# Edge counts of a graph layer made in spans of 50 destination nodes, and the order of the first stage around them

**Trace summary.** One profiled execution on the slowest core, in us unless ns is written; L12 is line 12 of the kernel. 1 busy time (PEld: TensorE's weight loads), 2 busy tenths in 40 slices (PEclk: granted clock), 3 DMA queues, 4 the chain that ended last, 5 costly groups with the idle time before them and its releaser, 6 DMA issues. The chain is left out here.

```text
span 1776.8 us, 24632 instructions
## 1 busy us (share of the span) xinstructions
PE 1583.6 (89%) x7931; PEld 1321.7 (74%) x7932; DVE 701.3 (39%) x1301; ACT 432.8 (24%) x675; POOL 447.3 (25%) x543
## 2 busy tenths in 40 slices
PE   1999999699999998999999999599991499979996
PEld 0676676477778886777778778499981499979995
DVE  6756655110004232000353566455535443353411
ACT  2112121110003121000210211145452044554421
POOL 4000000011111784322332100133414123342322
PEclk9999999899999999999999999899995599989998
DMA  3233323642336446433442310122223366686334
GB/s 123 97 97 106 108 81 95 185 154 98 101 130 214 189 158 183 161 126 139 142 171 93 115 54 35 54 87 112 113 105 131 128 186 168 184 259 168 86 72 82
DMA packets 62884, 226.03 MB, mean 127 GB/s; under 512 B 17403, under 2 KB 18171, under 8 KB 60663
## 3 DMA queue, kind: packets, MB, share of 16 engines
q1 hardware_dynamic: 44832, 159.43, 25.7%
q0 software_dynamic: 9888, 35.67, 8.5%
q10 hardware_dynamic: 8116, 30.29, 5.3%
HBM read 148.40 MB, written 76.98 MB: 127 GB/s over the span
## 5 line engine op out<-in xcount | busy, mean ns | idle before, releaser
L804 PE MATMUL dense_own<-wh,dense_xt 128*125 128x512 f32 x480 | 192.3, 401 | 1.6 <-DVE dense_xt L724 1.6
L805 PE MATMUL dense_own<-wl,dense_xt 128*125 128x512 f32 x480 | 189.8, 395 | 0.0
L806 PE MATMUL dense_own<-wh,dense_xt 128*125 128x512 f32 x480 | 189.6, 395 | 0.0
L319 DVE TENSOR_TENSOR dense_y<-dense_own,dense_mean 125x512 f32<-125x512 f32 x40 | 26.0, 686 | 333.1 <-PE dense_own L366 306.6
L364 PE MATMUL dense_own<-wh,dense_xt 128*125 128x512 f32 x320 | 129.4, 404 | 13.8 <-DMA dense_xt<-xt 11.5
L1354 PE MATMUL neigh_counted<-graph_hot_src,graph_hot_dst 128*125 128x416 f16 (+1 forms) x612 | 123.4, 357 | 13.9 <-DVE graph_hot_src L1296 13.9
L365 PE MATMUL dense_own<-wl,dense_xt 128*125 128x512 f32 x320 | 127.8, 400 | 0.0
L366 PE MATMUL dense_own<-wh,dense_xt 128*125 128x512 f32 x320 | 127.8, 399 | 0.0
L1354 PEld LDWEIGHTS neigh_counted<-graph_hot_src,graph_hot_dst 128*125 128x125 f16 x612 | 76.9, 140 | 59.7 <-DVE graph_hot_src L1296 41.3
L1296 DVE TENSOR_SCALAR graph_hot_src<-graph_node,graph_src 128x1250 f16<-128x1250 f16 x204 | 116.6, 572 | 0.0
L1775 PE MATMUL att_acc<-gh,att_ph 125*125 125x342 f32 x300 | 99.7, 332 | 14.0 <-DVE att_pl L1712 14.0
(11 more groups left out here) (315 smaller groups left out, 3478.0 us busy)
## 6 DMA issues: line engine op xcount, KB each, us to landing
dense_xt<-xt SPq DMA_DIRECT2D x20, 1000.0 KB, 5.1
expert_up_raw<-in_gate_up_t SPq DMA_DIRECT2D x16, 1056.0 KB, 5.1
xt<-neigh_xt SPq DMA_DIRECT2D x10, 1000.0 KB, 10.2
xt<-dense_xt SPq DMA_DIRECT2D x10, 1000.0 KB, 9.2
dense_x<-x SPq DMA_DIRECT2D x20, 500.0 KB
dense_raw<-in_w_self ACTq DMA_DIRECT2D x16, 512.0 KB, 6.7
expert_down_raw<-in_down_t SPq DMA_DIRECT2D x16, 512.0 KB, 10.4
counts_by_dst<-graph_by_dst SPq DMA_DIRECT2D x10, 610.4 KB
```

The lines of the kernel that those rows point to most:

```text
L804: pe.matmul(d.own[u][j][0:P, :], d.xt[u][:, 0, k, :], d.wh[:, k, cols], start=k == 0, stop=False)
L805: pe.matmul(d.own[u][j][0:P, :], d.xt[u][:, 0, k, :], d.wl[:, k, cols], start=False, stop=False)
L806: return pe.matmul(d.own[u][j][0:P, :], d.xt[u][:, 1, k, :], d.wh[:, k, cols], start=False, stop=k == K - 1)
```

**Timings so far.**

- median of 3 runs: 1773.61 us (1772.5 to 1776.26)
- profiled execution: 1778.42 us, span 1776.8 us
- PE busy: 1583.6 us (89% of the span)
- DVE busy: 701.3 us (39%)
- L1354, count matmuls (PE): x612, 123.4 us, 357 ns each
- L1296, one-hot of sources (DVE): x204, 116.6 us, 572 ns each
- L1382, L1383, L1384, products (PE): x160 each, 64.8, 63.2 and 63.2 us
- granted TensorE clock, mean: 0.953

**Task.**

```python
def _sage_layer(h, edge_src, edge_dst, deg_inv, W_self, W_neigh, b):
    msg = h[edge_src]
    agg = jax.ops.segment_sum(msg, edge_dst, num_segments=h.shape[0])
    mean = agg * deg_inv[:, None]
    return h @ W_self + mean @ W_neigh + b
deg = jax.ops.segment_sum(jnp.ones_like(edge_dst, dtype=x.dtype), edge_dst, num_segments=N)
deg_inv = 1.0 / jnp.maximum(deg, 1.0)
h = jax.nn.relu(_sage_layer(x, edge_src, edge_dst, deg_inv, W_self0, W_neigh0, b0))
out = _sage_layer(h, edge_src, edge_dst, deg_inv, W_self1, W_neigh1, b1)
```

**Change tried.** The two blocks become one, without barriers ahead of the count and ahead of the dense stages. The count runs over 25 spans of 50 destination nodes. A column of a span stands for (destination in the span, source tile), 50 x 10 = 500 columns, and the other side is the source's number within its tile, 125 columns; so an edge tile needs one matmul of 500 columns into one bank. Counting starts at any edge tile and goes on in steps of four. Two PSUM banks take turns, and the one-hots lie in a ring of 16. The count comes out by source; the transposes give the form by destination. The first two spans are counted ahead of the first products; the others are spread between the products, and VectorE interleaves its work likewise. VectorE, not GpSimd, makes the low part of the weights. The first four weight slices of the next stage are requested in the last tile, and the next stage waits for stored tiles by semaphores. `deg_inv` stays in SBUF.

```diff
+CHUNKS = 168
+STEP = 4
+RING = 16
+COLUMNS = CHUNKS + STEP
...
+CLOSE = 8
+WINDOW = 50
+WINDOWS = N // WINDOW
+WQ = WINDOW * T
+WINDOW_SLOT = [0, 1, 0, 1, 2]
...
+    PARTS = {0: [(0, 0, 0, WINDOW)], 1: [(0, WINDOW, 0, WINDOW)], 2: [(0, 2 * WINDOW, 0, WINDOW // 2), (1, 0, WINDOW // 2, WINDOW // 2)],
+             3: [(1, WINDOW // 2, 0, WINDOW)], 4: [(1, WINDOW // 2 + WINDOW, 0, WINDOW)]}
...
+        hot_row = local("hot_row", [128, RING, WQ], F16)
+        hot_column = local("hot_column", [128, RING, P + 3], F16)
...
+        x = [Map(nc, at + row_nine, name)(f"x{u}", [P, D]) for u, at in enumerate((GL_AT, GH_AT))]
...
+            def rstd_of(t, u):
                 pool.wait_ge(moments_ready, t + 1)
-                pool.tensor_tensor(rstd[u][:, :], moments[u][:, 1:2], eps[:, :], ALU.add).then_inc(var_eps, 1)
+                pool.tensor_tensor(rstd[u][:, :], moments[u][:, 1:2], const.eps[:, :], ALU.add).then_inc(var_eps, 1)
                 pool.wait_ge(var_eps, t + 1)
...
-                if fixed(t) and t == 1:
-
-                    for k in range(K):
-                        pool.wait_ge(w_high, k + 1)
-                        pool.tensor_tensor(wl[:, k, :], graph.raw[:, k, :], wh[:, k, :].bitcast(F32), ALU.subtract).then_inc(w_low, 1)
-                    degree(0, 0)
...
+            def evict(v, q):
+                act.wait_ge(counted_ready, q * 5 + (v + 1))
+                for n, (u, d0, at, dn) in enumerate(PARTS[v]):
+                    if (v, n) in ((0, 0), (2, 1)) and not (fixed(q) and q == 0):
+                        act.wait_ge(src_stored[u], 16 * q)
+                        act.wait_ge(round_ready, 6 * q - (3 if u == 0 else 0))
+                    ins = act.activation(by_src[u][:, :, d0:d0 + dn],
+                                         counted[v % 2][0:P, at * T:(at + dn) * T].rearrange("b (d a) -> b a d", a=T), ACT.Copy)
+                    ins.then_inc(by_src_ready, 1)
...
+                act.activation(by_dst[:, k0 * P:(k0 + kn) * P], count_turned[(u + r) % 2][0:P, 0:kn * P],
+                               ACT.Copy, accum_out=deg_parts[u][:, r:r + 1]).then_inc(by_dst_ready, 1)
...
+                        for n in range(const.SLOTS):
+                            const.load_slice(act, next_w, n)
...
+            def rows_in(v, w):
+                dve.tensor_scalar(row_in[WINDOW_SLOT[v]][:, :], row_no[:, :], base[:, bass.ds(w, 1)], None,
+                                  ALU.subtract).then_inc(row_in_ready, 1)
+            def hots(v, q):
+                w = q * 5 + v
+                begin, end = window_of(dve, v, q)
+                dve.wait_ge(row_in_ready, w + 1)
+                rows_of = row_in[WINDOW_SLOT[v]]
+                with dve.Fori(begin, end, STEP) as c:
+                    for h in range(STEP):
+                        slot = dve.snap((dve.snap(done) & (RING - STEP)) + h)
+                        dve.wait_ge(hot_free, dve.snap(done) + (h + 1))
+                        dve.tensor_scalar(hot_column[:, bass.ds(slot, 1), 0:P].rearrange("p o n -> p (o n)"), iota[:, 0:P],
+                                          column_no[:, bass.ds(c + h, 1)], None, ALU.is_equal)
+                        dve.tensor_scalar(hot_row[:, bass.ds(slot, 1), :].rearrange("p o n -> p (o n)"), iota[:, :],
+                                          rows_of[:, bass.ds(c + h, 1)], None, ALU.is_equal).then_inc(hot_ready, 1)
+                    dve.reg_add(done, done, STEP)
+                if not fixed(w) or w + 1 < WINDOWS:
+                    rows_in((v + 1) % 5, w + 1)
...
+                more = not fixed(t) or t + 1 < T
+                ahead = not fixed(t) or t + 2 < T
+                if u == 1:
+                    hots(4, q)
+                elif not (fixed(t) and t == 0):
+                    hots(1, q)
                 low(t, 0)
+                if more:
+                    turn(t + 1, 1 - u)
+                if u == 0:
+                    hots(2, q)
+                if ahead:
+                    stats_of(t + 2, u, q + 1)
+                if u == 0:
+                    hots(3, q)
+                elif more:
+                    hots(0, q + 1)
                 low(t, 1)
...
+                if ahead:
+                    apply(t + 2, u)
...
+            stats_of(0, 0, 0)
+            dve.wait_ge(packed_up, 1)
+            dve.tensor_copy(bounds[:, :], counted[1][0:1, 0:WINDOWS]).then_inc(bounds_ready, 1)
+            need(n[0])
+            dve.wait_ge(bounds_ready, 1)
+            rows_in(0, 0)
+            hots(0, 0)
+            apply(0, 0)
+            stats_of(1, 1, 0)
+            hots(1, 0)
+            turn(0, 0)
+            apply(1, 1)
+            for k in range(K):
+                split(k)
...
+            def count(v, q):
+                begin, end = window_of(pe, v, q)
+                bank = counted[v % 2]
+                if not (fixed(q) and q == 0 and v < 2):
+                    pe.wait_ge(by_src_ready, 6 * q + [0, -1, 1, 2, 4][v])
+                pe.matmul(bank[:, 0:WQ], zeros[:, :], iota[:, :], start=True, stop=False)
+                with pe.Fori(begin, end, STEP) as c:
+                    for h in range(STEP):
+                        slot = pe.snap((pe.snap(done) & (RING - STEP)) + h)
                         pe.wait_ge(hot_ready, pe.snap(done) + (h + 1))
...
+                        pe.matmul(bank[0:P, 0:WQ], hot_column[:, bass.ds(slot, 1), 0:P].rearrange("p o n -> p (o n)"),
+                                  hot_row[:, bass.ds(slot, 1), :].rearrange("p o n -> p (o n)"),
+                                  start=False, stop=False).then_inc(hot_free, 1)
+                    pe.reg_add(done, done, STEP)
+                pe.matmul(bank[:, 0:CLOSE], zeros[:, :], iota[:, 0:CLOSE], start=False, stop=True).then_inc(counted_ready, 1)
...
+                before = not (fixed(t) and t == 0)
+                more = not fixed(t) or t + 1 < T
+                round_before = lambda r: round_of(t - 1, 1 - u, q + (u - 1), r)
+                if not before:
+                    products(t, u, 0)
+                    turn(t + 1, 1)
+                    products(t, u, 1)
+                    count(2, q)
+                elif u == 0:
+                    count(0, q)
+                    round_before(0)
+                    products(t, u, 0)
+                    turn(t + 1, 1)
+                    count(1, q)
+                    round_before(1)
+                    products(t, u, 1)
+                    round_before(2)
+                    count(2, q)
+                else:
+                    count(3, q)
+                    products(t, u, 0)
+                    if more:
+                        turn(t + 1, 0)
+                    round_before(0)
+                    count(4, q)
+                    round_before(1)
+                    products(t, u, 1)
+                    round_before(2)
...
+            pe.wait_ge(bounds_ready, 1)
+            count(0, 0)
             turn(0, 0)
+            count(1, 0)
             tiles(pe, step)
+            for r in range(3):
+                round_of(T - 1, 1, T // 2 - 1, r)
+    def stored_rows(eng):
+        for u in range(2):
+            eng.wait_ge(xt_stored[u], 16 * (T // 2))
+    def stored_counts(eng):
+        for u in range(2):
+            eng.wait_ge(src_stored[u], 16 * (T // 2))
+        eng.wait_ge(dst_stored, 16 * T)
...
-    graph = GraphBuffers(nc)
-    prepare_phase(nc, "prepare", graph, edges_dst_chunks, edges_src_cols, edges_dst_cols, w_neigh0)
-    count_project_phase(nc, "neigh0", graph, x, xt0, wh, wl, gh, gl, counts_by_src, counts_by_dst, deg_inv,
-                        (counts, counts_by_src, counts_loaded[0][0]))
-    dense_phase(nc, wh, wl, gh, gl, counts, scores, counts_loaded, xt0, xt1, counts_by_src, deg_inv, x, h0, x1, x2,
+    const = Consts(nc)
+    stored_rows, stored_counts = count_project_phase(
+        nc, "neigh0", const, edges_dst_chunks, edges_src_cols, edges_dst_cols, w_neigh0, w_self0, x, xt0, wh, wl, gh, gl,
+        counts_by_src, counts_by_dst, (counts, counts_by_src, counts_loaded[0][0]))
+    dense_phase(nc, const, wh, wl, gh, gl, counts, scores, counts_loaded, xt0, xt1, counts_by_src, stored_rows, stored_counts, x, h0, x1, x2,
                 w_self0, w_neigh1, w_self1, w_ffn, att_w, bias0, bias1, train1, train2, ffn_bias, att_a)
     clear_semaphores(before)
     before = nc.snapshot_sems()
```

More of the change, by code:

```diff
@@ L42, in __call__, with __init__, load_slice @@
         return t
+class Consts:
+    SLOTS = 4
+    def __init__(self, nc):
+        place = Map(nc, CONST_AT, "const")
+        self.ident = place("ident", [128, 128])
+        self.square = place("square", [128, 128], mybir.dt.int32)
+        self.power, self.eps = place("power", [P, 1]), place("eps", [P, 1])
+        self.dinv = place("dinv", [P, T])
+        self.raw = Map(nc, RAW_AT, "const")("raw", [128, self.SLOTS, D])
+        self.raw_loaded = [nc.alloc_semaphore(f"const_raw_loaded{i}") for i in range(self.SLOTS)]
```

(130 more changed lines are left out.)

435 lines of the change are left out of this document (175 added, 260 removed).

**Effect.** Run time went down by 1.8%.

The changed kernel took 1742.46 us (1740.66 to 1743.87, 4 runs) where the old one took 1773.05 (1772.06 to 1776.26): a ratio of 0.9824, 95% interval 0.9807 to 0.9841. It is 31 us faster, where 100 were forecast.

A forecast was written before the change was run, and what follows sets the result against it. The prediction took TensorE to set the pace from 60 to 320 us, with the count at VectorE's speed. Its terms, 64 + 5 - 7 + 28 + 10 = 100 us off 1773.6, gave 1673 us, range 1648 to 1704.

The forecast's parts named there:

- the count takes TensorE less time: After the first product, counting was to cost TensorE 43 us instead of 107: 64 us off, plus 5 us for bank matmuls.
- one-hots at 1.3 us each because of register work: Risk on VectorE: ring slots and addresses in registers make an edge tile 1.3 us instead of 0.45, kernel about 1800; 2%.
- The handover, forecast as 10 us of gain: Before the dense stage: early weights and no barrier leave about 8 of TensorE's 18.3 us idle, 10 us less.
- the 34.3 of the forecast: Handover, last product to end of first own dense product: 44.3 us in the old kernel less the forecast 10.
- The stage, forecast at 188 us from the first half product to the last: Counting stage laid out from the sum: first half product done at 40 us, last product at 228.
- 7 us for new waits: Counting stage: 7 us given back because VectorE's and TensorE's work per node tile were close.
- An edge tile on VectorE was also put at 0.45 us: VectorE in the count: 625 columns per edge tile for 1375, estimated at 0.45 us instead of 0.62.
- VectorE's 15 us of work per node tile: Counting stage: with 0.45 us per edge tile, VectorE was to have about 15 us of work per node tile.
- TensorE's 17.5 us beside it: Counting stage: TensorE was to have some 17.5 us of work per node tile, close to VectorE's 15.
- The start, forecast 28 us earlier: First half product to end near 40 us instead of 68.5, held back by the weight splits.
- What the prediction said of GpSimd: At the start: one-hots take 2.67 us instead of 0.54 while GpSimd subtracts; that work moves to VectorE.

**Why the prediction was wrong.**

**What was right.** The kernel did get faster because the count takes TensorE less time: its matmuls kept it busy 72.5 us instead of 123.4. The last product ended 49 us earlier. What it feared, one-hots at 1.3 us each because of register work, did not come: they follow each other every 0.59 us.

**Main cause of the shortfall.** 100 us were forecast and 31 came. In the traces, where 67 us are missing, 8 us of them lie at the start (up to the end of the first half product, 24 matmuls), 33 us in the counting stage (from there to the last product) and 26 us at the handover (from there to the end of the first own product of the dense stage). The count took TensorE 51 us less and the last product came 49 us earlier, but 16 of these 49 went back at the handover. In the stage and at the handover the freed time of TensorE turned into waits, and into a lower clock after them.

**The handover, forecast as 10 us of gain, was a loss of 16.** From the last product to the end of the first own product the old kernel needs 44.3 us and the new one 60.1. The step that failed was that with weights requested early and no barrier some 8 of 18.3 us of TensorE's idle time would be left. The barrier's wait, 10.3 us, did go, and with the 6.6 us for x it made 16.8 us; in the new kernel three waits of 9.0, 3.2 and 20.6 us stand there. The prediction looked at waits for weights and at the meeting of the engines, and not at what stands in SyncE's queue. In the new order the counts by destination come out one tile late, so that the stores of the last two tiles, 1250 packets of 500 bytes each, fall between the last product and the first loads. The old kernel issued the last of them at 306.7, 12 us before its last product was done, and it ran under the products. The new kernel also has one buffer for these counts where the old one had two, so that ScalarE had to wait for the store of the last tile but one before it could write the counts of the last: these are the 9.0 us. The load of x was issued at 301.8 and TensorE waited 20.6 us for it.

With the last store behind the loads the kernel took 1732.9 us instead of 1742.5, and the handover 49.8 us instead of 60.1. With VectorE's one-hots made earlier and a buffer of its own for the last counts as well it took 1731.4 us, with a handover of 58.5; with the store of the last tile but one moved behind the loads too it took 1725.7 us, and the handover 304.7 - 260.2 = 44.5 us, about what it took before the change. The bytes moved from 250 to 310 us were no fewer (12.5 MB, and 12.3 in the changed kernel), so it is their order. That accounts for 15.6 of the 26 us; the other ten, by which 44.5 us still miss the 34.3 of the forecast, stay open. The description of the change had it that no barrier stands ahead of the dense stages; the trace shows that the engines still meet at the end of the block (1.3 us of ScalarE's waiting), so that everything behind the last counts by destination waited for their 9.0 us.

The DMA row of the changed kernel from 270 to 283 us (tenths of the 16 engines in 40 slices) shows how slowly such a store moves:

```profile
DMA  9997113323333333333333333333423323323323
GB/s 391 416 403 315 76 46 113 97 75 92 102 106 85 85 83 85 83 83 80 86 83 85 85 80 85 82 85 85 139 92 138 154 108 123 154 108 123 154 108 123
```

The share stays at a third of what 16 engines can do, at some 83 GB/s, while the transfers just before, weights above all, had moved at 400. The Trainium skill, "DMA: Bandwidth & Descriptors", section "Why a DMA increments its semaphore by 16 and not by 1", states that a transfer issued this way runs on the largest number of engines up to 16 that divides the outermost dimension of both its sides. By that rule 125 rows give 5 of 16, or 0.31, and the trace's third agrees. No run gave this store another number of rows or another size of packet, so which of the two makes it slow is not shown. The loads and stores of counts have 125 rows too, and stand in the same queue. From 283.4 to 301.8, while SyncE stood on one load, the weights moved as well and the DMA engines were busy to 0.83, at 267 GB/s; how much of those 18.4 us is due to them was not tested.

**The stage, forecast at 188 us from the first half product to the last, took 222.** Two terms were mis-sized. First, the forecast gave back 7 us for new waits. In a cycle of two tiles, 47.8 us, TensorE idled 5.2 us: two counts stand back to back there, and VectorE had the one-hots of the second one only 3.5 to 4.0 us after TensorE asked, as it had waited for the products, for the next x and for the start of a new span (1.2 us). Second, the forecast left the clock out. The old kernel ran the whole stage at a granted clock of 1.00; the new one has 0.89 in this cycle, with the 1.2 GHz level behind the long wait (0.50 from 108 to 112 us, after 3.5 us of waiting), where 24 products take 7.3 us instead of 5.7. A clock of 0.89 over 47.8 us is up to 5.3 us of work lost, less where TensorE was held up by VectorE anyway: the eight count matmuls right behind the wait came at the pace of the one-hots, 4.9 us where eight of them otherwise took 1.7. 5.2 and 5.3 us over some four and a half cycles are 47 us, and the 33 us that were missed and the 7 that were allowed lie within it. An edge tile on VectorE was also put at 0.45 us and took 0.59: from the start of a 500-column one-hot to the next instruction it is 0.42 us, hardly less than the 0.45 us with 1250 columns, though its length fell from 0.54 to 0.34. Whether a fixed time of the instruction or the register work in front of the next one fills the rest, no run separates. VectorE's 15 us of work per node tile came out (15.7), but from 80 to 240 us it stood another 22.4 us with nothing to wait for, mostly where a span or a loop of four begins. TensorE's 17.5 us beside it don't follow from the prediction's own terms: 27.2 us from one tile's products to the next in the old kernel, less 69 us over nine tiles, are 19.5. Neither number enters the sum.

What was tried on it: with VectorE's one-hots made earlier the last product came 10 us earlier (1734.7 us in all) and the clock from 80 to 240 us rose from 0.90 to 0.94, but the wait moved to another count and that cycle kept its 47.7 us, as VectorE then waited 6.5 us for x. VectorE is not the plain bottleneck: 5.7 us more work for it in a cycle cost 1.4 us, while 4.5 us more for TensorE cost 3.7 (1.3 and 2.8 us over three cycles). That points to a row of waits at fixed places, each hiding the next, and not to one engine that is full; it is argued from these runs, as none removed all the waits. How much of it the clock makes by itself stays open: no run held the clock at its upper level while the waits stood.

**The start, forecast 28 us earlier, was 20.** The first product began at 39.4 us and not near 34 (40 less its 5.7 us), since the splits of the weights came behind both counted spans on VectorE, from 38.0 us on. And its 24 matmuls took 8.7 us instead of 5.7: the first fourteen started some 0.43 us apart, as matmuls at the 1.2 GHz level do in this trace, the others mostly 0.23. The profile shows a granted clock of 1.00 from 39.4 to 48.1, so whether the clock or the splits, which VectorE made until 47.2, held them stays open. What the prediction said of GpSimd was right: one-hots of 2.67 us beside its subtractions were gone once it did none. The Trainium skill, "SBUF — State Buffer", section "SBUF: two separate sides", states that VectorE, in a mode that uses two ports, and GpSimd share a pair of ports, which the one that starts first locks for its whole instruction; both traces agree, with 2.67 us for a one-hot beside GpSimd's subtractions and 0.54 without in the old kernel, and 0.34 us for the shorter one in the new.

**What to carry to other kernels.**

When work is taken off the busiest engine, list what each transfer queue holds at the next stage boundary, in order: a store that used to hide under that work now stands ahead of the loads that the next stage needs. A change that makes an engine wait a few microseconds in every cycle should be costed twice, for the wait and for the matmuls at the lower clock behind it. And the time from one instruction to the next need not shrink with its columns (0.42 us here for 500 columns, 0.45 for 1250): take it from the distance between two starts in the trace, and for the new length from the shortest ones there.

**What was not expected of the hardware.**

- A store of 125 x 1250 values in packets of 500 bytes kept the DMA engines at a third of their share, at about 83 GB/s, and landed some 9 us after its issue. Issued from GpSimd's queue the same store landed after 14.6 us (median), and the kernel took 1758.3 us instead of 1742.5.
- Removing a wait of 9.0 us at the last tile, with a second buffer, gained nothing (1748.0 us for 1742.5, at the edge of the noise): TensorE then waited 18.3 us for the same loads behind the same stores.
- SyncE needed 18.35 us to issue one load behind such a store, so that the next load was not even in the queue in that time. With a second buffer for the last counts, which brought the store 6 us forward, it needed 29.5 us, and 32.5 us to issue one such store right behind another.
